# The second layer of the strong experts with its weights stationary, turned back by transposes

### Which function is being tuned?

```python
agg = segment_sum(h[src], dst, num_segments=N) / deg
logits = concatenate([h, agg], axis=-1) @ router_W[l] + router_b[l]
# the two highest logits of each node get softmax gates, the others 0
weak = relu(einsum('nh,ehf->nef', agg, weak_W[l]) + weak_b[l])
sh = relu(einsum('nh,ehf->nef', agg, strong_W1[l]) + strong_b1[l])   # 512 wide
strong = einsum('nef,efh->neh', sh, strong_W2[l]) + strong_b2[l]     # 256 wide
moe = einsum('ne,neh->nh', gate_dense, concatenate([weak, strong], axis=1))
h = h + sigmoid(h @ conf_W[l] + conf_b[l]) * moe
```

### Which lines change?

The second layer takes the weights as the stationary operand and streams all 512 nodes of the team, once for each half of the 256 outputs, so that the result comes out transposed. ScalarE copies it back into the buffer of the first layer's activations and adds the bias there (`take_output_t`). TensorE transposes it back, 128 x 128 at a time, into the same PSUM banks (`turn_back`), from where the gate is applied as before. `turn_back` stands between the two banks of the next group's weak product. The bias matmuls of the second layer fall away, and the tables that served them; the weak bias matmul uses a matrix of ones.

```diff
 def weak_experts(r, q, size, j, pair=range(2)):
-    for x in range(2):
+    for x in pair:
...
-        mm(ps_weak[x][:], even_rows[:], wk_parts[:, r, x * 512:(x + 1) * 512], start=True, stop=False)
+        mm(ps_weak[x][:], ones_b[:], wk_parts[:, r, x * 512:(x + 1) * 512], start=True, stop=False)
...
 def second(r, q, size, s):
     pe.wait_ge(relu_ready, n * 16 + (s * 4 + 4))
+    for half in range(2):
+        w(pe, mo_copied, n * 2 * NS + (2 * s + half - 1 if size == TEAM else 2 * s))
+        for c in range(4):
+            last = mm(ps_mo[half][:, 0:size * P], w2_w[:, c, s, half * P:(half + 1) * P], strong[s % 2][:, c, 0:size * P], start=c == 0, stop=c == 3)
+        last.then_inc(w2_ready, 1)
+
+def turn_back(r, q, size, s):
+    n = q + r * BATCHES
+    pe.wait_ge(outT_copied, n * 2 * NS + (2 * s + 2))
     for j in range(size):
-        if j % 2 == 0:
-            w(pe, mo_copied, n * 2 * NS + (2 * s + j // 2 - 1 if size == TEAM else 2 * s))
-        o = ps_mo[j // 2][:, j % 2 * H:(j % 2 + 1) * H]
-        mm(o, odd_rows[:], wk_parts[:, r, s * H:(s + 1) * H], start=True, stop=False)
-        for c in range(4):
-            last = mm(o, strong[s % 2][:, c, j * P:(j + 1) * P], w2_w[:, c, s, :], start=False, stop=c == 3)
+        for half in range(2):
+            last = nc.tensor.transpose(ps_mo[j // 2][:, j % 2 * H + half * P:j % 2 * H + (half + 1) * P],
+                                       strong[s % 2][:, half, j * P:(j + 1) * P], ident[:])
         if j % 2 or size == 1:
-            last.then_inc(w2_ready, 2 if size == 1 else 1)
+            last.then_inc(out_ready, 2 if size == 1 else 1)
...
 # TensorE's step
     if tail:
         second(r, q - 1, TEAM, NS - 1)
     turn_agg(r, q, size)
+    if tail:
+        turn_back(r, q - 1, TEAM, NS - 1)
     router(r, q, size)
...
         if s < size:
-            weak_experts(r, q, size, s)
+            weak_experts(r, q, size, s, (0,))
+        turn_back(r, q, size, s - 1)
+        if s < size:
+            weak_experts(r, q, size, s, (1,))
...
 # ScalarE
+def take_output_t(r, q, size, s):
+    n = q + r * BATCHES
+    act.wait_ge(w2_ready, n * 2 * NS + (2 * s + 2))
+    for half in range(2):
+        k = LAYERS * NS * 4 + (r * NS + s) * 2 + half
+        nc.scalar.activation(strong[s % 2][:, half, 0:size * P], ps_mo[half][:, 0:size * P], ACT.Identity, bias=b_t[:, k:k + 1])\
+            .then_inc(outT_copied, 1)
...
 # ScalarE's step
     if tail:
-        scale_strong(r, q - 1, TEAM, NS - 1)
+        take_output_t(r, q - 1, TEAM, NS - 1)
     for k in range(2):
         take_agg_t(r, q, size, k)
+    if tail:
+        scale_strong(r, q - 1, TEAM, NS - 1)
...
     relu(r, q, size, 1)
     gate_exp(r, q, size)
+    take_output_t(r, q, size, 0)
     weak_relu(r, q, size, 0)
     scale_strong(r, q, size, 0)
...
     relu(r, q, size, 2)
+    take_output_t(r, q, size, 1)
     if size > 1:
         weak_relu(r, q, size, 1)
     scale_strong(r, q, size, 1)
...
     relu(r, q, size, 3)
+    take_output_t(r, q, size, 2)
     if size > 1:
         weak_relu(r, q, size, 2)
     scale_strong(r, q, size, 2)
```

More of the change, by code:

```diff
@@ L130, in gnn_kernel @@
         place_tab = dram("place_tab", [P, CAP], I32)
-        parts_tab = dram("parts_tab", [6, LAYERS * NW * H], BF16)
+        parts_tab = dram("parts_tab", [3, LAYERS * NW * H], BF16)
         PART_ROWS = (0, 32, 64)
@@ L179, in gnn_kernel @@
         apart_i = sb("apart_i", [1, 1], I32)
-        bias_all = sb("bias_all", [P, 2, LAYERS * NW * H // P])
-        bias_parts_all = sb("bias_parts_all", [P, 3, 2, LAYERS * NW * H // P], BF16)
+        bias_all = sb("bias_all", [P, LAYERS * NW * H // P])
+        bias_parts_all = sb("bias_parts_all", [P, 3, LAYERS * NW * H // P], BF16)
         z_at = d_at + GROUPS * P // 2
@@ L223, in gnn_kernel @@
         rt_w = sb("rt_w", [P, LAYERS, 4, NE + 1])
-        b1_t = sb("b1_t", [P, LAYERS * NS * 4])
+        b_t = sb("b_t", [P, LAYERS * NS * 6])
         wk_parts = sb("wk_parts", [P, LAYERS, NW * H], BF16)
         rt_bias = sb("rt_bias", [NE + 1, LAYERS])
-        even_rows = sb("even_rows", [P, P], BF16)
-        odd_rows = sb("odd_rows", [P, P], BF16)
         w_out = sb("w_out", [P, 2, IN])
@@ L249, in gnn_kernel @@
         iota_i = prep_room[:, 0:P].bitcast(I32)
-        row_i = prep_room[:, P:2 * P].bitcast(I32)
         tri = prep_room[:, 2 * P:3 * P]
@@ L253, in gnn_kernel @@
         up_one, wrap = (weak[0][:].rearrange("p e n -> p (e n)")[:, i * P:(i + 1) * P] for i in range(2))
-        b1_rows = prep_room[0:LAYERS * NS * 4, 4 * P:5 * P]
+        b_rows = prep_room[0:LAYERS * NS * 6, 4 * P:5 * P]
         nodes = prep_room[:, 5 * P:5 * P + GROUPS].bitcast(I32)
@@ L345, in gnn_kernel @@
             "w1_ready", "relu_ready", "w2_ready", "mo_copied", "mo_added"))
+        outT_copied, out_ready = sem("outT_copied"), sem("out_ready")
         weak_ready, weak_copied, weak_added, h_done = sem("weak_ready"), sem("weak_copied"), sem("weak_added"), sem("h_done")
-        s_parts, s_strong_parts, s_out_parts = sem("s_parts"), sem("s_strong_parts"), sem("s_out_parts")
+        s_parts, s_bias_parts, s_out_parts = sem("s_parts"), sem("s_bias_parts"), sem("s_out_parts")
         hout_ready, houtT_ready, houtT_copied, b_out_ready, z_ready, var_ready, std_ready, rstd_ready = (sem(n) for n in (
@@ L368, in gnn_kernel @@
         WT_DMAS = 2 * 2 + 4
-        PAR_DMAS = 3 + 8 + 4 * LAYERS + 2 * (2 + 2 * HEADS)
+        PAR_DMAS = 4 + 7 + 4 * LAYERS + 2 * (2 + 2 * HEADS)
         @block.sync
@@ L385, in _ @@
             par(w_out[:], W_out.rearrange("(k p) n -> p k n", p=P))
-            par(b1_rows[:], strong_b1.rearrange("l s (c p) -> (l s c) p", p=P))
+            par(b_rows[0:LAYERS * NS * 4, :], strong_b1.rearrange("l s (c p) -> (l s c) p", p=P))
+            par(b_rows[LAYERS * NS * 4:, :], strong_b2.rearrange("l s (c p) -> (l s c) p", p=P))
             for row in PART_ROWS:
@@ L389, in _ @@
                 par(bias_out[row:row + 1, :], b_out.rearrange("(a n) -> a n", a=1))
-            par(bias_all[:, 0, :], weak_b.rearrange("l e n -> (l e n)").rearrange("(p k) -> p k", p=P))
-            par(bias_all[:, 1, :], strong_b2.rearrange("l e n -> (l e n)").rearrange("(p k) -> p k", p=P))
+            par(bias_all[:], weak_b.rearrange("l e n -> (l e n)").rearrange("(p k) -> p k", p=P))
             with nc.allow_non_contiguous_dma(reason="a few columns of weights"):
@@ L421, in _ @@
             for nth in range(len(PART_ROWS)):
-                sp.dma_start(parts_tab[2 * nth:2 * nth + 2, :].rearrange("h (p k) -> p h k", p=P), bias_parts_all[:, nth, :, :]).then_inc(s_weak_parts, 16)
+                sp.dma_start(parts_tab[nth:nth + 1, :].rearrange("h (p k) -> p (h k)", p=P), bias_parts_all[:, nth, :]).then_inc(s_weak_parts, 16)
             sp.wait_ge(s_weak_parts, 16 * len(PART_ROWS))
             for nth, row in enumerate(PART_ROWS):
-                sp.dma_start(wk_parts[row:row + 2, :, :].rearrange("p l n -> p (l n)"), parts_tab[2 * nth:2 * nth + 2, :]).then_inc(s_strong_parts, 16)
+                sp.dma_start(wk_parts[row:row + 1, :, :].rearrange("p l n -> p (l n)"), parts_tab[nth:nth + 1, :]).then_inc(s_bias_parts, 16)
             def keep_h0(b):
@@ L579, in _ @@
             nc.gpsimd.iota(nodes, pattern=[[P, GROUPS]], base=0, channel_multiplier=1)
-            nc.gpsimd.iota(row_i[:], pattern=[[0, P]], base=0, channel_multiplier=1)
             nc.gpsimd.memset(long_dummy[:], DUMMY)
@@ L775, in _ @@
             dve.drain().then_inc(s_in_parts, 1)
-            nc.vector.tensor_copy(bias_parts_all[:, 0, :, :], bias_all[:])
+            nc.vector.tensor_copy(bias_parts_all[:, 0, :], bias_all[:])
             for nth in range(1, len(PART_ROWS)):
                 dve.drain()
-                nc.vector.tensor_tensor(bias_all[:], bias_all[:], bias_parts_all[:, nth - 1, :, :], ALU.subtract)
+                nc.vector.tensor_tensor(bias_all[:], bias_all[:], bias_parts_all[:, nth - 1, :], ALU.subtract)
                 dve.drain()
-                nc.vector.tensor_copy(bias_parts_all[:, nth, :, :], bias_all[:])
+                nc.vector.tensor_copy(bias_parts_all[:, nth, :], bias_all[:])
             dve.drain().then_inc(s_parts, 1)
@@ L806, in _ @@
             nc.vector.tensor_scalar(meta[:, :, 3], nodes, float(HP), None, ALU.mult)
-            nc.vector.tensor_scalar(row_i[:], row_i[:], 1, None, ALU.bitwise_and)
             dve.drain()
-            nc.vector.tensor_copy(odd_rows[:], row_i[:])
-            nc.vector.tensor_scalar(even_rows[:], row_i[:], 0.0, None, ALU.is_equal)
             nc.vector.tensor_tensor(bucket1h, iota_b[:].unsqueeze(1).to_broadcast([P, GROUPS, P]),
@@ L1553, in _ @@
             act.wait_ge(s_prepP, 1)
-            nc.scalar.activation(b1_t[:], ps_weak[0][:, 0:LAYERS * NS * 4], ACT.Copy)
+            nc.scalar.activation(b_t[:], ps_weak[0][:, 0:LAYERS * NS * 6], ACT.Copy)
             act.drain().then_inc(s_prepP, 1)
@@ L1636, in relu @@
                 n = q + r * BATCHES
```

(18 more changed lines are left out.)

### Where does the old version spend its time?

The page is one execution under the profiler, slowest core; times in us unless marked ns, Lnnn a source line. Parts: engine busy times, 40 slices in busy tenths (PEclk is TensorE's granted clock), DMA queues, the critical chain, the costliest instruction groups (busy, mean ns, idle before and its releaser), DMA issues.

```text
span 8113.9 us, 56739 instructions
## 1 busy us (share of the span) xinstructions
PE 3632.7 (45%) x11898; PEld 2186.2 (27%) x12045; DVE 3255.0 (40%) x6294; ACT 1297.7 (16%) x2725; POOL 4117.4 (51%) x4324
## 2 busy tenths in 40 slices
PE   3128777776577777765776666660000000000000
PEld 2124444444444443443443433350000000000000
DVE  2124444443244343332343333334554444454443
ACT  0002222222122222221222222221000000000000
POOL 5664445543545445435444434426565565555565
PEclk7558888888688888886888888765555555555555
DMA  2342222222322222223221212112122122111121
GB/s 67 86 114 69 72 70 76 77 75 66 90 66 77 68 66 76 70 68 87 62 62 56 69 55 68 51 31 48 45 48 45 44 48 42 44 44 42 40 45 42
DMA packets 259371, 500.83 MB, mean 62 GB/s; under 512 B 104430, under 2 KB 146345, under 8 KB 258879
## 3 DMA queue, kind: packets, MB, share of 16 engines
q0 software_dynamic: 176592, 446.04, 21.3%
q1 hardware_dynamic: 62718, 36.97, 1.8%
q10 hardware_dynamic: 19952, 16.60, 0.6%
HBM read 464.44 MB, written 34.88 MB: 62 GB/s over the span
## 4 chain that ended last, share of the span: by engine, by line
PE 35%; issue 20%; another core or an unknown queue 16%; DVEq 13%; DVE 9%; ACT 2%; POOL 1%; ACTq 0%; DMA 0%; SPq 0%; POOLq 0%
PE ps_w1a L1987 6%; PE ps_w1b L1987 6%; PE ps_gate L2012 6%; PE ps_wide L2012 5%; PE ps_weak_a L1999 3%; PE ps_weak_b L1999 3%; DVE ps_wide L1433 3%; DVEq L1465 2%; DVEq L1405 1%; DVEq L1458 1%; DVEq L1478 1%; PE ps_weak_a L1971 1%; DVE h_res L1439 1%; DVEq L1475 1%
## 5 line engine op out<-in xcount | busy, mean ns | idle before, releaser
L660 POOL DMA_INDIRECT ring<-hidden_tab,stage x2400 | 2290.2, 954 | 2564.5 <-DVE ps_wide L990 1618.6
L660 POOL DMA_INDIRECT ring<-gat_tab,stage x1600 | 1527.6, 955 | 1217.9 <-issue 660.6
L1987 PE MATMUL ps_w1a<-agg_team_t,wbuf 128*128 128x512 f32 (+1 forms) x1248 | 645.3, 640 | 231.3 <-ACT strong L1641 128.1
L1987 PE MATMUL ps_w1b<-agg_team_t,wbuf 128*128 128x512 f32 (+1 forms) x1248 | 607.5, 611 | 132.2 <-ACT strong L1641 99.6
L2012 PE MATMUL ps_gate<-wbuf,strong 128*128 128x256 f32 x2400 | 620.9, 399 | 96.8 <-issue 95.0
L1181 DVE TENSOR_TENSOR h_res<-h_res,x_res 128x1024 f32 (+2 forms) x117 | 136.2, 1164 | 1226.8 <-ACT x_res L1650 1225.9
L2126 PE MATMUL ps_w1a<-ident,agg_team_t 128*128 128x128 f32 x28 | 7.8, 435 | 1267.6 <-DVE agg_team_t L1511 672.2
L997 DVE TENSOR_TENSOR ps_wide<-ps_wide,ring 128x1024 f32<-128x1024 f32 x418 | 515.2, 1233 | 127.4 <-issue 94.4
L2012 PE MATMUL ps_wide<-wbuf,strong 128*128 128x256 f32 x2304 | 558.1, 390 | 0.0
L2012 PEld LDWEIGHTS ps_gate<-wbuf,strong 128*128 128x128 f32 x2400 | 455.7, 200 | 242.2 <-issue 177.8
L2012 PEld LDWEIGHTS ps_wide<-wbuf,strong 128*128 128x128 f32 x2304 | 431.1, 198 | 85.1 <-issue 3.9
(11 more groups left out here) (405 smaller groups left out, 4672.6 us busy)
## 6 DMA issues: line engine op xcount, KB each, us to landing
ring<-hidden_tab,stage POOLq DMA_INDIRECT x2400
ring<-gat_tab,stage POOLq DMA_INDIRECT x1600
hidden_tab<-h_res ACTq DMA_DIRECT2D x24, 512.0 KB, 3.0
hidden_tab<-h_res SPq DMA_DIRECT2D x12, 512.0 KB
wbuf<-in_L_gnn_strong_W SPq DMA_DIRECT2D x6, 1024.0 KB
wbuf<-in_L_gnn_strong_W SPq DMA_DIRECT2D x12, 512.0 KB
gat_tab<-h_res SPq DMA_DIRECT2D x12, 272.0 KB
wbuf<-in_L_gnn_weak_W SPq DMA_DIRECT2D x6, 512.0 KB
```

Source lines behind the costliest of these rows:

```text
L660: return pool.indirect_dma_start(out=ring[:, b, 0:width], out_offset=None, in_=table, in_offset=bass.IndirectOffsetOnAxis(ap=stage[:, half ...
L1987: last = mm(ps_w1[c % 2][:, 0:size * P], w1_w[:, k, s, c * P:(c + 1) * P], agg_team_t[:, k, 0:size * P], start=k == 0, stop=k == 1)
```

### How long did it take before?

| what | value |
|---|---|
| time, median of 3 runs | 8066.16 us (8063.38 to 8074.25) |
| the profiled execution's own time | 8115.47 us |
| its span in the trace | 8113.9 us |
| busy in the span: TensorE, its weight loads, VectorE, ScalarE, GpSimd | 3632.7, 2186.2, 3255.0, 1297.7, 4117.4 us |
| busy between 1000 and 2000 us, in the same order | 738.29, 413.89, 424.31, 228.47, 496.22 us |
| granted TensorE clock between 1000 and 2000 us (1.00 is full speed) | 0.83 |

### What was predicted before the run?

TensorE's order of work was taken to bound the expert layers: some 10 us a step, 350 us in 36 steps, less 90 us for shrinking issue waits, on the kernel before gave 8325 us, range 8170 to 8470.

### Did it help?

Change in run time: +2.9%.

The kernel after the change takes 8307.98 us, the median of 9 runs (8263.69 to 8337.56); the kernel before took 8072.09 us over 10 runs. The ratio is 1.029 with a 95% interval of 1.0268 to 1.0312: slower by 236 us. The profiled execution of after took 8289.49 us, its span is 8287.9 us.

What follows compares the result with a forecast made beforehand.

Steps and rivals of the forecast that it cites:

- The main cause: Before the next weak product: ScalarE's two output copies and weak relu make TensorE wait 2.4 us more, 7 us a step.
- The busy time: TensorE, per expert: eight transposes add about 1.0 us, four bias matmuls save 0.44 us; +0.55 us, 2.2 us per step.
- the streamed columns of the second layer: TensorE's second layer: streamed columns stay; eight records of 256 took 1.89 us, four of 512 in the weak product 1.88 us.
- the copies of the fourth expert ahead of the aggregation's: On ScalarE at the step's end: the fourth expert's output copies stand ahead of the aggregation's, about 0.5 us.
- the offset: TensorE's issue waits: fewer instructions shrink them and part of the new wait falls into them; 90 us taken off.
- its new waits: TensorE waiting for ScalarE: 7 us a step at the weak bank, about 0.5 us for the fourth expert's copies.
- The strongest way to the other side: TensorE's issue waits go by instruction count and swallow the new wait whole, giving about 7950 us; chance of faster 0.14.

### Why was the prediction right, and which of its terms were not?

The forecast was 8325 us, slower, with a range of 8170 to 8470 us; the measured time is 8307.98 us, and the ratio 1.029. The direction and its reason were right. That the sum came out so near is in part luck: two of its terms were far too small, one on each side.

**The main cause: TensorE waits for ScalarE between the second layer and the next weak product.** The prediction said that the two copies of the transposed output, which can begin only when the second layer is over, stand ahead of the weak relu that frees the weak bank, and that this makes about 2.4 us more three times a step. In the trace after the change 65 of the 108 such waits over the three layers are of 2.42 or 2.43 us and 33 are longer, up to 18.6 us, against 0.45 us ahead of the weak product in the step of the kernel before that the prediction read; the idle time at this place rose from 63.9 to 381 us. With three of four row gathers of the second and third layer left out, so that hardly anything else disturbed the steps, the change cost 422 us, and putting the weak relu ahead of the copies, with all work left as it is, gave back 219 us of them, 52%. In an undisturbed step it is 9.4 of 14.2 us: 7.3 us of wait and 2.1 us of busy time at the lower clock. Putting a wait of the same kind into the kernel before, with no transposes and no copies, made it 6.5% slower.

With all gathers the shares are less clear. The same order took the ratio from 1.029 to 1.0159, 45% of the loss, and leaving out six of eight transposes took it to 1.0093. The two together give back more than was lost, so they share part of the cost, and no run splits it.

**The busy time: about right in an undisturbed step only.** The prediction had 2.2 us more a step for the transposes less the bias matmuls. Undisturbed, with the weak relu put first, TensorE was busy 2.7 us longer a step (79.1 against 76.4 us), some of it at the lower clock. With all gathers it was busy no longer than before, 3404 and 3393 us over the three layers. That the streamed columns of the second layer cost what they did holds: eight records of 512 columns took 3.60 us, where eight of 256 took 1.89 us.

**Missed: what the wait does to the clock and to the next team.** After an idle stretch of 2.43 us the weak product took 3.05 us, where it takes 1.88 us otherwise, at a granted clock of 0.63 for that stretch; over a step that is 2.1 us. The Trainium skill, "TensorE: Matmul & The Clock Gate", Part 1, says that the low clock is the default and activity releases it; the trace agrees as far as idle time of 2.43 us was followed by the lower of the two levels in 11 of 30 cases, and not in the other 19. The prediction gave 0.5 us to the copies of the fourth expert ahead of the aggregation's; what was seen is VectorE, which sums the last group only after the third expert's output: 2.4 us of wait a step. So the change costs 14.2 us a step without disturbance, where the prediction had about 10.

**The term that was mis-sized most: the offset.** The prediction took off 90 us because with fewer instructions the "issue" waits would shrink and the new wait would fall into them. Over the three layers they shrank by 292 us, from 718 to 426 us. The waits that came were larger too: for ScalarE 449 us more (608 to 1057) and for VectorE 78 us more (51 to 129), together 527 us where the prediction had some 270 us for its new waits. The two errors cancelled.

The bursts of gathers make the difference. Ten steps of the second layer lengthened by 142 us without the bursts, that is with three of four gathers left out (774.09 to 916.15), and by 77 us with them (1180.89 to 1258.00); over the kernel 14.2 us in 36 steps would be 511 us, an estimate from that one stretch, and 236 us were measured. TensorE's idle time grew alike in both stretches, by 94 us without the bursts and by 98 us with them. Its busy time rose by 48 us without them and fell by 21 us with them: there the granted clock was low before the change already, 0.85 and then 0.86, where it went from 1.00 to 0.97 without them. So the slower matmuls that the change brings into an undisturbed step were there already. This is read from the two pairs of traces; why the busy time fell with the bursts, no run shows. The prediction held TensorE's order for the limit; it is the limit only without the bursts, where the step of the kernel before is 98.7% busy. With them TensorE was idle for 28 of 118.1 us, and four steps of the third layer took 549.9 us before the change and 552.2 us after it.

**The strongest way to the other side did not come.** It was that the issue waits would swallow the new wait whole. They shrank by rather more than half of what the waits for ScalarE and VectorE grew. ScalarE's late starts, instructions that begin long after their input is there, now reach TensorE at more places: with the weak relu first and all gathers, the wait at the weak bank fell from 381 to 31 us, and those for the copies ahead of the transposes rose from 85 to 284 us. So the idle time moved on to the next place that waits for ScalarE.

What stays open: how much of the smaller "issue" waits of TensorE comes from its having fewer instructions and how much from its waiting for ScalarE in the same bursts; why leaving out six transposes gave 160 us for 121 us of busy time; and why the two passages from layer to layer grew by 20 us each, a term that the prediction does not have.

### What carries over to other kernels?

When a result has to go out to another engine and come back, look at what that engine does, in its own order, between the moment the result exists and the moment it frees a buffer that the first engine needs next: work that was hidden behind the first engine's matmuls becomes a wait in full if it is queued behind the new copy. Putting the return step between two halves of other work hides only what the other engine can begin in time. And price a wait twice, with the latency in an undisturbed step and with the late starts that the trace shows on that engine. Where the profile before already shows waits and a lower clock on the engine that seems to set the pace, part of the price is paid already; here 7.7 us a step came of 14.2 us.

### What did the runs show of the hardware?

Bursts of gathers hold the other engines back far more than their own transfers suggest. With three of four gathers of two layers left out, the kernel before fell from 8082.73 to 6807.35 us and a step of the second layer from 118.1 to 77.4 us, though the DMA engines' busy share of ten such steps was only 0.24 with all of them (0.11 without) and GpSimd issued for less than half of it (552.61 of 1180.89 us). In those ten steps ScalarE's idle time put down to another core or an unknown queue was 482 us in 54 waits, the largest group being

```profile
ACT x_res L1650 <- remote: 320.4, 28, 19.1
```

and with few gathers none is left. Of such idle time over the three layers of the kernel before, 82% lies inside bursts (gathers less than 1 us apart), which fill 60% of the time; of TensorE's "issue" waits 83%. What it is in a burst that keeps an instruction from starting (the delivery of instructions, the queues, a port) no run here shows. The Trainium skill, "Runtime: NRT & Kernel Launch", section "Instruction fetch mechanics", says that each engine's sequencer fetches its instructions through a DMA queue of its own and that this is mostly hidden; whether that fetch is what the gathers hold up was not tried.
